# Routing in six units and experts fed two pages at a time

## What was changed

Routing works in six units of 1, 1, 1, 1, 2 and 2 chunks. After each unit a running count decides how many pages each expert now holds; new pages are numbered behind those dealt so far, and the unit's rows get their slots and are sent at once. The normalised rows are made by ScalarE, straight into the array that is sent, and the router's bias is a 65th row of its weights. W1 is loaded twice, into partitions 0 to 63 and 64 to 127. In the experts stage one transpose turns two pages, one below the other; the W1 products of the two pages use the two halves of the rows and write to two banks; b1 is added in the relu, which is now one operation for each page. Small buffers, some waits, and most removed lines (which stand in the kernel above) are left out below.

```diff
-             (S.wr0[:, :], A["wr0"]), (S.br0[:, :], A["br0"].partition_broadcast(128)),
+             (S.wr0[0:D, :], A["wr0"]), (S.wr0[D:D + 1, :], A["br0"].rearrange("(o e) -> o e", o=1)),
...
-    NQ = 4
-    QB = B // NQ
+    UNITS = [(0, 1), (1, 1), (2, 1), (3, 1), (4, 2), (6, 2)]
+    NU = len(UNITS)
+    HALF = 63.5
...
-            sp.dma_start(S.w1_0[0:D, :, :], A["w1_0"].rearrange("e d h -> d e h")).then_inc(S.experts_in, 16)
-            sp.dma_start(S.w1_0[D:D + 1, :, :].rearrange("p e h -> p (e h)"), A["b1_0"].rearrange("(o e) h -> o (e h)", o=1)
-                         ).then_inc(S.experts_in, 16)
+            for half in (0, D):
+                sp.dma_start(S.w1_0[half:half + D, :, :], A["w1_0"].rearrange("e d h -> d e h")).then_inc(S.experts_in, 16)
+            sp.dma_start(S.b1_0[:, :], A["b1_0"]).then_inc(S.experts_in, 16)
...
+            def slots(u, first, chunks):
+                n = CH * chunks
+                q = slice(CH * first, CH * first + n)
+                now, then = held[:, u % 2, :], held[:, (u + 1) % 2, :]
+                wide = lambda a: bc(a.unsqueeze(1), [128, n, E0])
+                rk, jp, sm = rank[:, 0:n, :], jump[:, 0:n, :], slot_m[:, 0:n, :]
+                done, do, wait = sl.done, sl.do, sl.wait
+                done(V.tensor_tensor(over[:, :], count[:, :], now, ALU.subtract))
+                done(V.scalar_tensor_tensor(base[:, :], now, -HALF, page[:, :], ALU.add, ALU.add))
+                dve.wait_ge(ranked, u + 1)
+                wait()
+                done(V.tensor_tensor(count[:, :], count[:, :], S.ps[6 + u % 2][:, 0:E0], ALU.add))
+                wait()
+                done(V.tensor_tensor(rk, S.ps[4 + u % 2][:, 0:n * E0].rearrange("p (b e) -> p b e", e=E0), wide(over[:, :]), ALU.add))
+                sl.mark(("ranks taken", u))
+                done(V.tensor_scalar(turns[:, :], count[:, :], 1.0 / 128, ROUND, ALU.mult, ALU.add))
+                wait()
+                done(V.tensor_tensor(sm, rk, wide(base[:, :]), ALU.add))
+                do(V.tensor_scalar(then, turns[:, :], -ROUND, 128.0, ALU.add, ALU.mult))
+                do(V.tensor_tensor(added[:, :], then, now, ALU.subtract))
+                do(V.tensor_tensor_scan(ends[:, u, :], bc(one[:, :], [128, E0]), added[:, :],
+                                        0.0 if u == 0 else ends[:, u - 1, E0 - 1:E0], ALU.mult, ALU.add))
+                do(V.tensor_tensor(step[:, :], ends[:, u, :], then, ALU.subtract))
+                do(V.tensor_tensor(step[:, :], step[:, :], page[:, :], ALU.subtract))
+                done(V.scalar_tensor_tensor(jp, rk, HALF, wide(step[:, :]), ALU.is_ge, ALU.mult))
+                done(V.scalar_tensor_tensor(move[:, :], added[:, :], 0.0, step[:, :], ALU.is_gt, ALU.mult))
+                wait()
+                done(V.tensor_tensor(sm, sm, jp, ALU.add))
+                done(V.tensor_tensor(page[:, :], page[:, :], move[:, :], ALU.add))
+                wait()
+                for j in range(2):
+                    done(V.tensor_tensor(picked[:, j, 0:n, :], hot[:, j, q, :], sm, ALU.mult))
+                wait()
+                for j in range(2):
+                    done(V.reduce_sum(slot_f[:, j, q], picked[:, j, 0:n, :], AX.X))
+                wait()
+                do(V.tensor_copy(S.slot_u[:, :, q], slot_f[:, :, q]))
+                sl.mark(("slots", u))
...
+            for u, (first, chunks) in enumerate(UNITS):
+                for c in range(first, first + chunks):
+                    choose(c, c % 2)
+                slots(u, first, chunks)
             sl.mark("routed")
...
+            for u, (first, chunks) in enumerate(UNITS):
+                sl.after(pool, ("slots", u))
+                for b in range(first * CH, (first + chunks) * CH):
+                    for j in range(2):
+                        nc.gpsimd.indirect_dma_start(A["slot_x"], bass.IndirectOffsetOnAxis(ap=S.slot_u[:, j, b:b + 1], axis=0),
+                                                     S.xn[:, b, :], None).then_inc(scattered[j], 16)
+            for j in range(2):
+                pool.wait_ge(scattered[j], 16 * B)
...
+            def count(u, first, chunks):
+                st.after(pe, "marked", first + chunks - 1)
+                if u >= 2:
+                    sl.after(pe, ("ranks taken", u - 2))
+                n = CH * chunks
+                out = S.ps[4 + u % 2]
+                M(out[:, 0:n * E0], S.triS[:, :], both[:, CH * first:CH * first + n, :].rearrange("p b e -> p (b e)"),
+                  start=True, stop=False)
+                for k in range(n):
+                    M(out[:, k * E0:n * E0].rearrange("p (b e) -> p b e", e=E0), S.ones_bf[:, :],
+                      bc(both[:, CH * first + k, :].unsqueeze(1), [128, n - k, E0]), start=False, stop=(k == n - 1))
+                for k in range(n):
+                    last = M(S.ps[6 + u % 2][:, 0:E0], S.ones_bf[:, :], both[:, CH * first + k, :], start=(k == 0), stop=(k == n - 1))
+                last.then_inc(ranked, 1)
...
+            def normal(c):
+                for b in range(c * CH, c * CH + CH):
+                    last = N(S.xn[:, b, :], S.h[:, b, :], ACT.Identity, scale=S.rstd[:, b:b + 1], bias=nmr[:, b:b + 1])
+                last.then_inc(normed, 1)
+
+            def copy_x(c, r):
+                act.wait_ge(turned, c + 1)
+                if c >= 2:
+                    act.wait_ge(scored, c - 1)
+                N(xT[0:D, r, :], S.ps[r][0:D, :], ACT.Copy).then_inc(xT_copied, 1)
...
-        xsT = sb("xsT", [128, 2, W])
-        w1e = sb("w1e", [128, 2, CH, HID])
+        xsT = sb("xsT", [128, 2, NP2, 128])
+        w1e = sb("w1e", [128, 2, NP2, HID])
+        b1T = sb("b1T", [HID, E0])
...
-                    for k in range(CH):
-                        last = nc.tensor.transpose(S.ps[r][0:D, T * k:T * k + T], xs[:, r, k, :], S.ident[:, :])
+                    for j in range(NP2):
+                        last = nc.tensor.transpose(S.ps[r][:, T * j:T * j + T],
+                                                   xs[:, r, 2 * j:2 * j + 2, :].rearrange("p a d -> p (a d)"), S.ident[:, :])
                     last.then_inc(turned, 1)
 
             def turn(i, more):
                 for r in range(2):
                     pe.wait_ge(xsT_copied, i * 2 + r + 1)
-                    for k in range(CH):
-                        if k == 0:
-                            pe.wait_ge(w1_copied, (i * 2 + r) * CH + CH)
-                        last = M(S.ps[2 + r][:, T * k:T * k + T], w1e[:, r, k, :], xsT[:, r, T * k:T * k + T],
-                                 start=True, stop=True)
+                    pe.wait_ge(w1_copied, (i * 2 + r) * CH + CH)
+                    for j in range(NP2):
+                        for a in range(2):
+                            rows = slice(D * a, D * a + D)
+                            last = M(up_bank(r, a)[:, T * j:T * j + T], w1e[rows, r, j, :], xsT[rows, r, j, :],
+                                     start=True, stop=True)
                     last.then_inc(h_ready, 1)
                 if more:
                     turn_rows(i + 1)
                 for r in range(2):
-                    pe.wait_ge(relued, i * 2 + r + 1)
+                    pe.wait_ge(relued, (i * 2 + r) * CH + CH)
                     pe.wait_ge(w2_copied, (i * 2 + r) * CH + CH)
 
                     pe.wait_ge(y_copied, i * 2 + r + 1)
+                    if i == 0 and r == 1:
+                        pe.wait_ge(b1_copied, 1)
                     for k in range(CH):
-                        last = M(S.ps[4 + r][:, D * k:D * k + D], hidT[:, r, k, :], w2e[:, r, k, :], start=True, stop=True)
+                        last = M(S.ps[6 + r][:, D * k:D * k + D], hidT[:, r, k, :], w2e[:, r, k, :], start=True, stop=True)
...
-                    N(xsT[0:D, r, :], S.ps[r][0:D, :], ACT.Copy).then_inc(xsT_copied, 1)
+                    N(xsT[:, r, :, :].rearrange("p j t -> p (j t)"), S.ps[r][:, 0:NP2 * T], ACT.Copy).then_inc(xsT_copied, 1)
...
-            def turn(i, more):
+            def turn(i, experts):
                 for r in range(2):
                     dve.wait_ge(h_ready, i * 2 + r + 1)
-                    V.tensor_scalar(hidT[:, r, :, :].rearrange("p k t -> p (k t)"), S.ps[2 + r][:, :], 0.0, None,
-                                    ALU.max).then_inc(relued, 1)
-                if more:
-                    experts = owners(dve, i * 2 + 2, 2 * CH)
-                    for r in range(2):
-
-                        dve.wait_ge(y_ready, i * 2 + r + 1)
-                        copy_w2(experts, r)
-
             split_b2(dve)
-            dve.wait_ge(S.experts_in, 64)
+            dve.wait_ge(b1_turned, 1)
+            V.tensor_copy(b1T[:, :], S.ps[7][:, 0:E0]).then_inc(b1_copied, 1)
+            dve.wait_ge(b1_copied, 1)
             experts = owners(dve, 0, 2 * CH)
             for r in range(2):
                 copy_w2(experts, r)
+            for i in range(0, NG // 2):
```

(153 more changed lines are left out.)

25 lines of the change are left out of this document (11 added, 14 removed).

## The computation

```python
def _L0_ffn_ref(x, Wr, br, W1, b1, W2, b2):
    xf = x.reshape(-1, D)
    logits = xf @ Wr + br
    topk_logits, topk_idx = jax.lax.top_k(logits, TOP_K)
    gates = jax.nn.softmax(topk_logits, axis=1)
    combine = jnp.zeros((T, E), xf.dtype).at[jnp.arange(T)[:, None], topk_idx].add(gates)
    for e in range(E):
        h = jax.nn.relu(xf @ W1[e] + b1[e])
        y = h @ W2[e] + b2[e]
        out = out + combine[:, e:e + 1] * y
# around it: h = h + _L0_ffn_ref(_layernorm(h), ...), then grouped attention and a second mixture
```

## Baseline

| what | value |
|---|---|
| median of three executions | 794.41 us |
| the profiled execution, its own time | 794.87 us |
| its span | 793.1 us |
| mean granted TensorE clock | 0.799 |
| scatter issues on GpSimd, first start to last start | 320.5 to 402.6 us |
| busy in 380 to 400 us: TensorE, VectorE, ScalarE, GpSimd | 0.00, 0.00, 0.00, 15.23 us |
| busy in 450 to 470 us: TensorE, VectorE, ScalarE, GpSimd | 19.90, 11.84, 7.55, 9.07 us |
| granted clock in these two stretches | 0.50, 1.00 |

### One profiled run, no edit

How to read it: one execution, slowest core, us unless ns; L and a number is a source line. 1 busy time by engine, 2 the same in 40 slices (tenths; PEclk the granted TensorE clock), 3 DMA queues, 4 the chain that set the end, 5 groups by cost and what they waited for, 6 DMA issues and landing times. The chain is left out here.

```text
span 793.1 us, 12067 instructions
## 1 busy us (share of the span) xinstructions
PE 499.1 (63%) x4134; PEld 362.1 (46%) x4135; DVE 489.7 (62%) x1515; ACT 230.4 (29%) x394; POOL 245.9 (31%) x335
## 2 busy tenths in 40 slices
PE   0698599100089374073008999846677666999997
PEld 0366477100067251062007998323444343677676
DVE  5687533599949797931025555135888873567666
ACT  0221132760033111010002343023345444544441
POOL 1121221485500000677724442466654100000000
PEclk9999999655579555555558999876688998999999
DMA  4143000000000620000013554101110000000000
GB/s 166 34 119 139 1 1 1 0 0 0 0 1 2 129 87 0 19 26 26 25 27 79 121 113 95 22 19 23 21 20 17 2 2 1 1 14 7 7 14 14
DMA packets 58122, 27.69 MB, mean 35 GB/s; under 512 B 48298, under 2 KB 55178, under 8 KB 57293
## 3 DMA queue, kind: packets, MB, share of 16 engines
q1 hardware_dynamic: 37070, 18.53, 8.8%
q10 hardware_dynamic: 16896, 4.20, 2.4%
q0 software_dynamic: 4096, 4.20, 2.1%
HBM read 15.37 MB, written 11.54 MB: 34 GB/s over the span
## 5 line engine op out<-in xcount | busy, mean ns | idle before, releaser
L1314 POOL DMA_INDIRECT slot_x<-xn,slot_u x64 | 63.9, 998 | 41.1 <-DVE before L1264 21.9
L1732 POOL DMA_INDIRECT yg<-slot_y,slot_u x64 | 61.7, 964 | 29.9 <-issue 18.2
L2126 PE MATMUL banks<-w,hid 128*128 128x64 f32 x512 | 63.9, 278 | 0.0
L2126 PEld LDWEIGHTS banks<-w,hid 128*128 128x128 f32 x512 | 59.6, 191 | 7.2 <-issue 7.2
L2014 DVE TENSOR_TENSOR parts<-banks,share 128x512 f32<-128x512 f32 x32 | 34.3, 1073 | 35.1 <-PE banks L2126 35.1
L1035 PE MATMUL banks<-ident,qk_rows 128*128 128x128 f32 x32 | 6.1, 323 | 74.5 <-PEq L764 74.5
L2186 ACT ACTIVATE hid<-banks,b 128x512 f32<-128x512 f32 x64 | 40.4, 684 | 35.9 <-PE banks L2117 35.9
L1555 POOL COPY w1e<-w 65x128 f32 x128 | 32.9, 305 | 52.6 <-PE banks L1450 39.2
L1441 PE MATMUL banks<-ident,xs 128*64 128x128 f32 x128 | 17.9, 285 | 48.3 <-DVE xsT L1541 48.3
L1477 ACT ACTIVATE xsT<-banks 64x512 f32<-64x512 f32 x32 | 17.4, 585 | 86.6 <-PE banks L1441 86.6
L1523 DVE COPY w2e<-w 128x64 f32 x128 | 20.4, 219 | 33.4 <-PE banks L1461 29.8
(11 more groups left out here) (370 smaller groups left out, 1247.9 us busy)
## 6 DMA issues: line engine op xcount, KB each, us to landing
slot_x<-zeros SPq DMA_DIRECT2D x4, 1024.0 KB, 7.0
xs<-slot_x SPq DMA_DIRECT2D x32, 128.0 KB, 2.4
slot_y<-ys ACTq DMA_DIRECT2D x32, 128.0 KB, 1.9
x_bc<-in_x SPq DMA_DIRECT2D x1, 2048.0 KB
w<-in_w SPq DMA_DIRECT2D x1, 2048.0 KB
idx_bc<-idx_scratch SPq DMA_DIRECT2D x1, 1024.0 KB, 4.7
slot_x<-xn,slot_u POOLq DMA_INDIRECT x64, 2.1
yg<-slot_y,slot_u POOLq DMA_INDIRECT x64
```

What stands on the lines that cost most here:

```text
L1314: nc.gpsimd.indirect_dma_start(A["slot_x"], bass.IndirectOffsetOnAxis(ap=S.slot_u[:, c, b:b + 1], axis=0), S.xn[:, b, :], None).then_inc(s ...
L1732: nc.gpsimd.indirect_dma_start(yg[:, j, b, :], None, A["slot_y"], bass.IndirectOffsetOnAxis(ap=S.slot_u[:, j, b:b + 1], axis=0)).then_inc( ...
L2126: last = M(y_bank(k)[:, D * e:D * e + D], hid[:, r, e, T * k:T * k + T], S.w2_1[:, e, :], start=False, stop=(e == E1 - 1))
```

## Forecast, written ahead of the run

The prediction took the scatter on GpSimd, with b2 work as second limit, to bound the route stage and TensorE the experts stage; 32 + 8 + 4 - 1 + 2 = 45 us gave 749 us, range 732 to 766 us.

## Measured

Faster: a run takes 4.9% less time than it did.

The change takes the kernel from 794.36 us (median of four) to 755.32 us (median of four, 753.43 to 755.93), a ratio of 0.951 with a 95% interval of 0.949 to 0.953. The forecast was 749 us with a range of 732 to 766 us, so the direction and the range held, and the forecast was 6 us too low.

The account below looks back on a forecast made before the run.

Parts of the forecast that it names:

- The limit of the route stage: End of the route stage: GpSimd's scatter, started after the first unit, ends near 371 us; the stage ends about 32 us earlier.
- a second limit: End of the route stage: the b2 work, about 25 us behind the last slots, ends near 373 us.
- The estimate of the units: Routing on VectorE: 10.5 us per one-chunk unit, about 18 us per two-chunk unit; first slots near 279 us, sixth unit's near 346.
- Transposes: Experts stage, TensorE: the transposes halve in number, which gives about 8 us.
- W1 products on halves of the rows: Experts stage, TensorE: gain only where halves overlap; 64-row weight loads hardly shorter than full rows, so 4 us counted.
- Relus, the step that failed: Experts stage, VectorE: eight relus instead of two in a turn put it near the limit and take back perhaps 1 us.
- Start of the stage: Start of the experts stage: dropping the padding before the first transpose gives 2 us.
- The way to the other side: Experts stage: VectorE's relus and weight copies chain with TensorE, clock drops to 1.2 GHz, 83 us double, near 830 us; slower 0.04.

## Afterwards

### Why the prediction was right, and where it was off

**The main cause.** The kernel became 39 us faster mainly because the scatter of the rows, 64 transfers that GpSimd issues one every 1.3 us, now runs while later rows are still being routed, instead of mostly behind the routing. The experts stage starts at 379.3 us instead of 410.5 us, 31.2 of the 39.1 us by which the span shrank. With the new route stage but all rows sent only after the last slots were known, it started at 431.0 us and the kernel took 805.61 us, more than before the change: the new routing by itself is longer, and sending at once is worth 51.7 us against that.

**The limit of the route stage was called rightly.** The prediction said that the route stage would end about 32 us earlier, with the scatter at its end and the work on the second bias as a second limit close behind. The stage started 31.2 us earlier. The scatter alone would have given more: its last issue started 33.5 us earlier. The bias work took 2.3 us of that back (7.9 us behind 369.1 us would be 377.0 us, and the stage started at 379.3 us), and without the bias work the stage started at 376.1 us. Two sizes in the sum were off; that the difference was not is luck. The stage ended 7 us later than the sum had it before the change (410.5 us and not near 403.6 us) and 6 us later after it (379.3 us and not 373 us), for different reasons. The bias work ended 34 us behind the last slots (345.0 to 378.9 us), where 25 us had been put (and 346 and 25 make 371 us, not the 373 us of the prediction): 25 us is the span of its additions, which did stay at 25 us, and leaves out the 8.5 us of page owners, gates and first products ahead of the first addition. And before the change the stage's end was taken as the end of the last transfer, while between the last issue's start and the next stage lie 7.9 us in the three traces where the scatter is last.

**The estimate of the units was close.** It put 10.5 us for one chunk and 18 us for two, with the first slots at 279 us and the last at 346 us. The slots came every 9.7 to 10.0 us and every 16.8 us, from 281.9 to 345.0 us. GpSimd stood idle once, for 5.1 us, ahead of the first two-chunk unit, where the estimate's sizes give 7.6 us.

**The experts stage is where most of the 6 us are missing.** The prediction gave it 13 us: 8 for half as many transposes, 4 for the W1 products, 2 for the padding, less 1 for the relus. It gave 8.7 us. The other 2 us are 0.8 us in the route stage, 0.8 us behind the experts stage and rounding. Each of the terms was mis-sized:

- Transposes: they fell from 17.9 to 12.2 us, 5.7 us and not 8, since one that turns 128 columns takes 0.66 us for four where one of 64 columns took 1.04 us for eight.
- W1 products on halves of the rows: they fell by 13.0 us (33.8 to 20.8 us) and not by 4. The prediction read from a weight load of 64 rows, which is no shorter than one of 128, that little would be gained. The reading was right and the inference was not: that row had no second half beside it. At half clock 16 weight loads took 3.49 us with 128 rows, 3.48 us with 64 rows alone, and 1.79 us on alternating halves. With all 128 rows in each product and nothing else changed the products took 35.7 us: the two halves run at the same time. The Trainium skill says the same, on the page "TensorEngine Tiling (Array Packing)", section "Key Properties": different tiles can execute weight loads and matmuls in parallel; the trace agrees, 1.16 us a turn against 2.00 us with all rows.
- Relus, the step that failed: "take back perhaps 1 us". They took back about 8 us: with two wide relus a group instead of four, and without b1, a turn took 3.54 us instead of 4.12 us, 0.58 us in each of some 14 turns. Of this 5.5 us reached the stage in that run (73.8 us instead of 79.3 us), as TensorE then waited for loads of rows. The prediction counted VectorE's load, which did not become the limit (43.6 of 55 us busy), and not the chain. Eight relus need 2.16 us a turn instead of 1.27 us, and those of the first group stand in the chain from W1 products to W2 products with only 0.66 us of transposes to cover them. TensorE's wait for them rose from 1.3 to 6.2 us and the W2 products, paced by them, from 31.0 to 35.7 us (1.5 us of this is the slow clock of the first turn, below). How much of it is the split of the relus and how much the added b1 was not tried. The Trainium skill's page "TensorEngine Tiling (Array Packing)" warns in its section "PSUM Bottleneck" that tiling speeds up TensorE and not the emptying of its banks, so that after a fourfold speedup the copy may become the limit. Here the W1 products were 1.7 times as fast, and TensorE waited for the relus in nearly every turn.
- Start of the stage: to its first W2 product it took 9.3 us instead of 13.8 us, 4.5 us and not 2. The three paddings were 2.7 us of the 4.5. The rest was not taken apart; a likely part is that the change also left out a run-time check of the page owners' range: GpSimd's first copy of W1 began 2.9 us behind the last padding before, and 1.0 us behind the stage's start after.

TensorE's transposes and W1 products fell by 18.7 us in the stage and 8.7 us reached its end: 4.5 us at the start, 6.1 us in the fourteen turns behind the first (63.9 to 57.9 us), and 2.0 us taken back by the first turn.

**A term that was put at nothing: the clock of the first turn.** The granted clock was 0.50 until 395 us after the change, 16 us into the stage, and until 423.5 us before it, 13 us into the stage and just ahead of the first W2 products. In the first turn after the change the W2 products took 3.68 us instead of 2.14 us, and the turn 6.53 us instead of 4.54 us before the change. Ahead of it TensorE had been busy for 4.99 of 9.2 us. With the new route stage and the old experts stage the clock was 1.00 in this turn, and with either variant of the new experts stage (wide relus, all 128 rows) it averaged 0.7 there again, so this comes with the new experts stage; which of its edits brings it was not tried.

**The way to the other side did not come.** The prediction's strongest rival, behind its 0.04 for slower, was that VectorE's relus and TensorE would chain and the clock drop to 1.2 GHz, which would double TensorE's time in the stage. The chain came. The clock was late by a turn and then held: it was 1.00 from 400 to 455 us, with TensorE busy for 50.3 of 55 us.

### What to carry to other kernels

Where a queue of transfers with a fixed price for each issue stands alone behind the computation that feeds it, start it with the first part, even if the computation gets longer: here the last slots came 11 us later (345.0 us instead of 333.6 us), and the next stage began 31.2 us earlier. Before counting a saving on an engine that is 98% busy, write down one turn as a chain: what the saved work had been covering (here the relu of the first group under the transposes) comes to light when it shrinks. An operation that empties PSUM (TensorE's output memory) can be dear on that chain even where its engine has idle time: one relu for each page, with the bias added, took 2.16 us a turn where one for each group had taken 1.27 us. One for each bank, without the bias, took 1.42 us, so before splitting down to pages it pays to try whether the bias can go elsewhere.

### What the runs showed of the hardware

- Eight fp32 products of 64 rows (16 records, 128x128 outputs), on the two halves of the rows in turn, took 1.16 us, against 2.00 us with 128 rows each, at a granted clock of 1.00. At 0.50 the weight loads of 16 records took 1.79 us on alternating halves, 3.48 us with 64 rows on one half alone, and 3.49 us with 128 rows.
- A relu from PSUM of 128x128 fp32 with a bias column took 343 ns as a record and 270 ns for each in a row of eight (2.16 us; the records overlap); of 128x256 without bias 417 ns and 355 ns; of 128x512 without bias 676 ns and 635 ns.
- GpSimd's issue of a scatter of 128 rows took 0.96 us and 0.30 us until the next, at best, whether other engines worked or not. Single ones took up to 1.39 us after the change, and up to 1.15 us among the last 18 of them; without the b2 work the last 18 took 0.96 us at most. From the last one's start to the first load behind the barrier lie 7.9 us, of which its execution (0.96 us) and landing (2.1 us) explain three at most; what fills the rest was not tried.
- TensorE's granted clock rose from 0.50 to 1.00 some 7 us behind the start of the first turn's W2 products after the change (388.6 to 395.5 us), with TensorE busy without a gap since 388.6 us and for 4.99 of the 9.2 us before. In the turns that followed it stayed at 1.00 with waits of 0.30 us in nearly each turn of 4.12 us.
